# Attention of a conv and attention hybrid: one ordered list of units per engine, router of the last chunks moved into the next batch, keys and values ahead of queries, four PSUM banks in one ring

## The edit

Each engine gets an ordered list of its own. A unit is a letter and a number: `T`, `K`, `V`, `Q` are the transposes and projections, `D` the sums, `z` and `w` the normalizer, `o`, `x`, `r` a chunk's output, norm and router; on VectorE the norm of a half is split into `n` and `b`, the normalizer into `z` (frees the bank) and `g` (reciprocal and split), the router into `r` and `s`, the sums into `D` and `E`. A `+` marks a unit of the next batch, a `-` one of the batch before. So the norm transpose and router of chunks 6 and 7 (`x6`, `x7`, `r5` to `r7`) run among the next batch's steps, and a chunk's `x` on TensorE stands two or three chunks of `o` behind its own. Keys and values now stand ahead of queries. The loop over pairs of batches is gone; the periods are written out, and waits are on constants. The two pairs of banks become one ring of four, taken in the order of TensorE's list. The buffer of finished rows (`xrow`) has six places instead of four.

```diff
-        RB = 4
+        RB = 6
...
-        psA = [ctx.enter_context(nc.psum_tensor(f"qA{i}", [P, 512], F32)) for i in range(2)]
-        psZ = [ctx.enter_context(nc.psum_tensor(f"qZ{i}", [P, 512], F32)) for i in range(2)]
+        ring = [ctx.enter_context(nc.psum_tensor(f"qR{i}", [P, 512], F32)) for i in range(4)]
         psO = [ctx.enter_context(nc.psum_tensor(f"qO{i}", [P, 512], F32)) for i in range(2)]
         psT = [ctx.enter_context(nc.psum_tensor(f"qT{i}", [P, 512], F32)) for i in range(2)]
...
-        after, at = {}, 0
-        for key, count in ((("o", 0), 1), (("o", 1), 2), (("w", 5), 2), (("o", 2), 3), (("x", 0), 3), (("o", 3), 2), (("x", 1), 3), (("o", 4), 2), (("x", 2), 2),
-                           (("o", 5), 3), (("x", 3), 3)):
-            after[key] = stepsA[at:at + count]
...
-        def walk(engine, stage_a, stage_p, stage_b, before=None):
...
+        PE_ORDER = """o0 x6- r5- o1 T0_0+ T1_0+ T2_0+ T3_0+ x7- r6- K0_0+ w4 K1_0+ w5 V0_0+ o2 w6 V1_0+ w7 r7- Q0_0+ Q1_0+ o3 Q2_0+ x0 Q3_0+ o4
+                      T0_1+ T1_1+ T2_1+ T3_1+ x1 r0 K0_1+ o5 K1_1+ x2 r1 V0_1+ V1_1+ Q0_1+ o6 D+ Q1_1+ x3 r2 Q2_1+ z0+ o7 Q3_1+ x4 r3
+                      z1+ w0+ w1+ w2+ w3+ x5 r4""".split()
+        ACT_ORDER = """x6- e4- T0_0+ T1_0+ T2_0+ T3_0+ e5- x7- K0_0+ K1_0+ e6- Q0_0+ Q1_0+ e7- Q2_0+ x0 Q3_0+ T0_1+ T1_1+ T2_1+ T3_1+ x1 K0_1+ e0
+                       K1_1+ x2 Q0_1+ e1 Q1_1+ x3 Q2_1+ e2 Q3_1+ x4 e3 x5""".split()
+        DVE_ORDER = """n0+ o0 x7- b0+ s4- r5- o1 x0 T0_0+ T1_0+ T2_0+ T3_0+ s5- r6- K0_0+ w4 K1_0+ s6- w5 V0_0+ o2 x1 w6 V1_0+ w7 r7- Q0_0+ s7- Q1_0+ n1+
+                       o3 x2 Q2_0+ b1+ Q3_0+ o4 x3 T0_1+ T1_1+ T2_1+ T3_1+ r0 K0_1+ s0 o5 x4 K1_1+ r1 V0_1+ V1_1+ D+ s1 Q0_1+ o6 x5 E+ Q1_1+ r2 Q2_1+ s2 z0+ g0+
+                       o7 x6 Q3_1+ r3 s3 z1+ w0+ w1+ w2+ w3+ g1+ r4""".split()
+        POOL_ORDER = "n0+ o0 o1 o2 n1+ o3 o4 o5 o6 o7".split()
+        SP_ORDER = "o0 x7- s4- o1 s5- s6- o2 s7- o3 o4 x3 s0 o5 s1 o6 s2 o7 s3".split()
+
+        def periods(order):
+
+            for x in order:
+                if x[-1] == "+":
+                    yield 0, x[:-1]
+            for t in range(NB):
+                for x in order:
+                    if x[-1] == "+":
+                        if t + 1 < NB:
+                            yield t + 1, x[:-1]
+                    elif x[-1] == "-":
+                        if t:
+                            yield t - 1, x[:-1]
+                    else:
+                        yield t, x
+            for x in order:
+                if x[-1] == "-":
+                    yield NB - 1, x[:-1]
...
+        RING = 4
+        ring_at = {u: i for i, u in enumerate(u for u in periods(PE_ORDER) if u[1][0] in "TKVQDzw")}
+        ring_units = list(ring_at)
...
+        def prev(count, engine, t, name, c, step=1):
+
+            if c >= step:
+                count.wait(engine, t, f"{name}{c-step}")
+            else:
+                count.wait(engine, t, f"{name}{c-step+NC8}", 1)
+
+        def bank(t, x):
+            return ring[ring_at[t, x] % RING]
...
+                def free(t, x):
+
+                    i = ring_at[t, x] - RING
+                    if i < 0:
                         return
...
+                    t, x = ring_units[i]
+                    count, event = {"T": (dveA, "hl"), "K": (dveA, "fK"), "Q": (dveA, "fQ"), "V": (dveA, "v"), "D": (dveP, "kd"), "z": (dveZ, "ze"), "w": (dveY, "y")}[x[0]]
+                    count.wait(pe, t, event + x[1:])
+
+                for t, x in periods(PE_ORDER):
+                    p = t % 2
+                    if x[0] in "TKVQ":
+                        m, h = int(x[1]), int(x[3])
+                        free(t, x)
+                        out = bank(t, x)
+                        if x[0] == "T":
+                            if m == 0:
+                                dveA.wait(pe, t, f"hb{h}")
+                            for c in range(CH):
+                                mm = nc.tensor.transpose(out[:, c * P:(c + 1) * P], hb[:, c, m * P:(m + 1) * P], consts["ident"][:, :])
+                        else:
+                            if x[:2] == "K0":
+                                dveA.wait(pe, t, f"hl{KC-1}_{h}")
+                            n = slice((m + {"Q": 0, "K": 4, "V": 6}[x[0]]) * P, (m + 1 + {"Q": 0, "K": 4, "V": 6}[x[0]]) * P)
...
+                    elif x[0] == "z":
+                        h = int(x[1])
+                        dveP.wait(pe, t, "kb")
+                        dveA.wait(pe, t, f"fQ{KC-1}_{h}")
+                        free(t, x)
                         for k in range(KC):
...
+                    if x[0] == "n":
+                        h = int(x[1])
+                        v.wait_ge(tb_in[p][h], (t // 2 + 1) * 16)
+                        dveA.wait(v, t, "mv0") if h else dveA.wait(v, t, "mv1", 1)
                         for c in range(CH):
                             ins = nc.vector.bn_stats(st6[:, c, :], tb[:, p, h * CH + c, :])
...
+                        dveA.inc(ins, f"st{h}")
+                        dveA.wait(v, t, f"st{h}")
+                        dveA.wait(v, t, "hb0") if h else dveA.wait(v, t, "hb1", 1)
                         settle(v, spare[1])
+                        dveA.inc(ins, f"mv{h}")
+                    elif x[0] == "b":
+                        h = int(x[1])
+                        poolA.wait(v, t, f"rs{h}")
+                        dveA.wait(v, t, f"mv{h}")
+                        peU.wait(v, t, f"T{KC-1}_0") if h else peU.wait(v, t, f"T{KC-1}_1", 1)
                         for c in range(CH):
                             ins = nc.vector.tensor_scalar(hb[:, c, :], tb[:, p, h * CH + c, :], mv[:, c, 0:1], rs[:, c, 1:2], ALU.subtract, ALU.mult)
...
+                    elif x[0] == "z":
+                        h = int(x[1])
+                        peZ.wait(v, t, x)
+                        dveZ.inc(nc.vector.tensor_scalar(zr[:, :], bank(t, x)[0:HQ, :], 1e-6, None, ALU.add), f"ze{h}")
+                    elif x[0] == "g":
+                        h = int(x[1])
+                        dveZ.wait(v, t, f"ze{h}")
+                        dveZ.inc(nc.vector.reciprocal(zr[:, :], zr[:, :]), f"zr{h}")
+                        dveZ.wait(v, t, f"zr{h}")
+                        peW.wait(v, t, f"w{KC-1}") if h else peW.wait(v, t, f"w{2*KC-1}", 1)
+                        dveZ.inc(nc.vector.tensor_copy(zh[:, :], zr[:, :]), f"zh{h}")
+                        dveZ.wait(v, t, f"zh{h}")
+                        dveZ.inc(nc.vector.tensor_tensor(zl[:, :], zr[:, :], zh[:, :].bitcast(F32), ALU.subtract), f"zl{h}")
...
+                    elif x[0] == "x":
+                        c = int(x[1])
+                        poolB.wait(v, t, f"rs{c}")
+                        g = t * NC8 + c
+                        v.wait_ge(row_out[g % RB], (g // RB + 1) * 16)
+                        dveX.inc(nc.vector.tensor_scalar(xrow[:, g % RB, 0:C], tb[:, p, c], mv1[:, c % 4, 0:1], rs1[:, c % 4, 1:2], ALU.subtract, ALU.mult), f"xn{c}")
+                    elif x[0] == "r":
```

More of the change, by code:

```diff
@@ L1067, in attention @@
         p_out = sem("p_out")
[L1069 to L1088, removed]
@@ new lines, in events @@
+        def events(order, **per):
+            out = []
+            for t, x in periods(order):
+                if t == 0:
+                    out += [f"{e}{x[1:]}" for e in per.get(x[0], "").split()]
+            return out
+        RING = 4
+        ring_at = {u: i for i, u in enumerate(u for u in periods(PE_ORDER) if u[1][0] in "TKVQDzw")}
+        ring_units = list(ring_at)
+        peU = Count(sem("pe_qu"), events(PE_ORDER, T="T", K="K", V="V", Q="Q"))
+        peD, peZ, peW = Count(sem("pe_qd"), ["D"]), Count(sem("pe_qz"), ["z0", "z1"]), Count(sem("pe_qw"), [f"w{i}" for i in range(2 * KC)])
@@ new lines, in attention @@
+        peO, peX, peR = (Count(sem(f"pe_q{x}"), [f"{x}{c}" for c in range(NC8)]) for x in "oxr")
+        actA = Count(sem("act_qa"), events(ACT_ORDER, T="hT", K="nK eK", Q="nQ eQ"))
+        actX, actE = Count(sem("act_qx"), [f"xT{c}" for c in range(NC8)]), Count(sem("act_qe"), [f"ex{c}" for c in range(NC8)])
+        dveA = Count(sem("dve_qa"), events(DVE_ORDER, n="st mv", b="hb", T="hl", K="cK fK", Q="cQ fQ", V="v"))
+        dveP = Count(sem("dve_qp"), "kk0 kk1 kd kb wop".split())
+        dveZ = Count(sem("dve_qz"), [f"{x}{h}" for h in range(2) for x in ("ze", "zr", "zh", "zl")])
@@ new lines, in attention @@
+        dveY = Count(sem("dve_qy"), [f"y{i}" for i in range(2 * KC)])
+        dveO = Count(sem("dve_qo"), [f"{x}{c}" for c in range(NC8) for x in ("t2_", "st_", "mv_")])
+        dveX = Count(sem("dve_qx"), [f"xn{c}" for c in range(NC8)])
+        dveR = Count(sem("dve_qr"), [f"{x}{c}" for c in range(NC8) for x in ("lg", "mx", "nm")])
+        dveS = Count(sem("dve_qs"), [f"{x}{c}" for c in range(NC8) for x in ("rc", "pr", "pa")])
+        poolA = Count(sem("pool_qa"), [f"{x}{h}" for h in range(2) for x in ("ve", "rs")])
```

(185 more changed lines are left out.)

250 lines of the change are left out of this document (47 added, 203 removed).

## What the kernel has to compute

```python
def reference(x, ...):
...
    x = x + _L0_conv_ref(_gn(x), ...)          # layer 0
    t = _to_tokens(x)                          # (8, 1024, 512)
    t = t + _L1_attn_ref(_ln_t(t), g, wq, wk, wv, wo)
    t = t + _L1_ffn_ref(_ln_t(t), ...)         # router of 32 experts, 256 tokens each
    return _from_tokens(t, x)

def _L1_attn_ref(x, g, wq, wk, wv, wo):        # 8 heads of 64, 4 key/value heads
    h = _rmsnorm(x, g)
    q = (h @ wq.T).reshape(B, S, 8, 64) * scale
    k = (h @ wk.T).reshape(B, S, 4, 64) * scale
    v = (h @ wv.T).reshape(B, S, 4, 64)
    k, v = repeated for two query heads each
    Q, K = _phi(q), _phi(k)                    # max(elu(.), -0.99) + 1
    KV = sum over tokens of K * v              # one number per head and channel
    K_sum = sum over tokens of K
    Z = einsum('bhsd,bhd->bhs', Q, K_sum)
    Y = Q * KV / (Z + 1e-06)
    return Y @ wo.T
```

## Where the time went without the edit

| | |
|---|---|
| time, median of 3 runs | 4949.49 us (4948.03 to 4950.68) |
| the profiled execution's own time | 4953.32 us |
| its span in the profile | 4951.5 us |
| mean granted clock of TensorE, share of full | 0.911 |
| TensorE matmul busy (PE) | 4145.6 us, 84% |
| weight load (PEld) | 2906.2 us, 59% |
| VectorE (DVE) | 2848.0 us, 58% |
| ScalarE (ACT) | 1700.9 us, 34% |
| GpSimd (POOL) | 938.2 us, 19% |

### Its profile

The page is one execution under the profiler, slowest core; times in us unless marked ns, Lnnn a source line. Parts: engine busy times, 40 slices in busy tenths (PEclk is TensorE's granted clock), DMA queues, the critical chain, the costliest instruction groups (busy, mean ns, idle before and its releaser), DMA issues. The chain is left out here.

```text
span 4951.5 us, 57221 instructions
## 1 busy us (share of the span) xinstructions
PE 4145.6 (84%) x19160; PEld 2906.2 (59%) x19160; DVE 2848.0 (58%) x5096; ACT 1700.9 (34%) x2714; POOL 938.2 (19%) x1049
## 2 busy tenths in 40 slices
PE   2799999999999999999577778778761599999998
PEld 1566666666666666666344455445531377777776
DVE  5577766666777766666344444444447455555553
ACT  1344444444444444443211112111100244444443
POOL 3122222222222222222100000000010222222221
PEclk9799999999999999999787888778875799999999
DMA  8222222222222222221201101111010355555553
GB/s 300 102 86 96 83 93 95 90 99 89 97 96 85 99 89 92 99 86 61 79 18 42 50 32 44 40 46 48 24 70 15 98 148 144 145 146 156 156 153 80
DMA packets 162241, 454.20 MB, mean 92 GB/s; under 512 B 21752, under 2 KB 24136, under 8 KB 161568
## 3 DMA queue, kind: packets, MB, share of 16 engines
q1 hardware_dynamic: 143536, 401.94, 23.6%
q0 software_dynamic: 18416, 48.55, 4.6%
HBM read 371.48 MB, written 79.44 MB: 91 GB/s over the span
## 5 line engine op out<-in xcount | busy, mean ns | idle before, releaser
L596 PE MATMUL ring<-xnh,wt 128*128 128x512 f32 x1152 | 487.8, 423 | 12.6 <-ACT xnh L743 6.5
L597 PE MATMUL ring<-xnl,wt 128*128 128x512 f32 x1152 | 461.1, 400 | 0.0
L598 PE MATMUL ring<-xnh,wt 128*128 128x512 f32 x1152 | 460.9, 400 | 0.0
L706 PE MATMUL ring<-wcf,yb 128*128 128x512 f32 x1024 | 456.9, 599 | 0.0
L970 DVE TENSOR_TENSOR es<-es,gm 128x512 f32<-128x512 f32 x256 | 252.9, 993 | 315.9 <-ACT es L803 315.9
L932 DVE SCALAR_TENSOR_TENSOR cv<-raw,cw,cv 128x512 f32<-128x512 f32 x432 | 354.7, 821 | 93.4 <-ACT cv L779 77.9
L1857 ACT CAST wdh<-wdr 128x1024 fp32r<-128x1024 f32 x176 | 184.2, 1048 | 472.6 <-PE psD L1842 286.4
L1927 DVE TENSOR_TENSOR wdl<-wdr,wdh 128x1024 fp32r<-128x1024 f32 x176 | 215.3, 1225 | 177.9 <-ACT wdh L1857 177.7
L706 PEld LDWEIGHTS ring<-wcf,yb 128*128 128x128 f32 x1024 | 190.4, 191 | 215.3 <-issue 215.3
L1955 DVE TENSOR_TENSOR al<-av,ah 128x512 fp32r<-128x512 f32 (+1 forms) x176 | 121.9, 693 | 325.3 <-ACT ah L1874 325.2
L596 PEld LDWEIGHTS ring<-xnh,wt 128*128 128x128 f32 x1152 | 223.4, 194 | 117.7 <-issue 43.6
(11 more groups left out here) (308 smaller groups left out, 8341.7 us busy)
## 6 DMA issues: line engine op xcount, KB each, us to landing
wt<-win_split SPq DMA_DIRECT2D x288, 512.0 KB, 3.3
wdr<-in_w_down SPq DMA_DIRECT2D x176, 512.0 KB, 3.8
wur<-in_w_up SPq DMA_DIRECT2D x32, 682.5 KB, 4.8
rows<-xrow SPq DMA_DIRECT2D x64, 272.0 KB, 2.1
gx<-in_x_ch SPq DMA_DIRECT2D x8, 2048.0 KB, 14.5
xc<-in_x_ch SPq DMA_DIRECT2D x16, 1024.0 KB, 5.0
xres<-in_x_tok SPq DMA_DIRECT2D x64, 256.0 KB, 3.7
tokens<-xres SPq DMA_DIRECT2D x64, 256.0 KB, 2.1
```

The source lines that it names most:

```text
L596: nc.tensor.matmul(out[:, :], wt[:, s, 0, q], xnh[:, i, :], start=(i == 0), stop=False)
L597: nc.tensor.matmul(out[:, :], wt[:, s, 0, q], xnl[:, i, :], start=False, stop=False)
L598: mm = nc.tensor.matmul(out[:, :], wt[:, s, 1, q], xnh[:, i, :], start=False, stop=(i == KC - 1))
L706: mm = nc.tensor.matmul(out[:, :], yb[:, d, :], wcf[:, d, :], start=(d == 0), stop=(d == NZ - 1))
```

## On the chip

The kernel now needs 6.9% less time.

The changed kernel takes 4606.73 us (median of 4 runs, 4603.82 to 4609.69), the kernel before 4949.62 us (4 runs, 4948.03 to 4950.68). The ratio is 0.9308, 95% interval 0.9291 to 0.9324: about 343 us less. The forecast was 4740 us with a range of 4630 to 4840; the direction was right, the gain 1.6 times as large as forecast.

A forecast was written before the change was run, and what follows sets the result against it. The prediction took TensorE in the attention, stopped by waits for VectorE, as the bound: 4949 less 170 us of waits and 40 us for the clock gives 4739, called 4740 us, between 4630 and 4840.

The forecast's parts named there:

- the term for the clock: TensorE in the attention: with fewer gaps, part of the time at the lower clock level comes back, estimated at 40 us.
- the term for the waits: TensorE's four waits in the attention: 287.9 us in all, 227 us removable, 170 us saved.
- TensorE sets the pace of the attention: Attention: in a typical stretch of 123 us TensorE is busy 94.27 us, VectorE only 57.40; its stops are in the waits.
- Each unit moves two or three chunks behind its producer: Attention lists: units that stopped TensorE move two or three chunks behind their producers; of 287.9 us of waits, 227 removable.
- A quarter of the removable waits comes back: Attention: a quarter of 227 us returns as new waits, VectorE being about 70% busy with an in-order list; 170 us saved.
- Straight code in place of the loop counts nothing: Loops written out as straight code: left at zero in the forecast sum.
- Strongest rival: Attention: seven in-order lists couple badly, late producers hold VectorE and bank releases; 320 us cost, about 5040 us; slower 0.05.

## Looking back

### Why the gain was larger than forecast

The stage is the attention, from TensorE's first transpose of a normed half to the last transpose of the router's probabilities; idle is its length less TensorE's busy time.

The main cause of the measured gain is the new order of the lists, and in it above all the place of one VectorE instruction. Before, the norm of an output chunk, whose statistics had been taken two outputs earlier, stood in VectorE's list behind the evacuation of the projection that TensorE had only just finished; the chunk's transpose, next in TensorE's list, waited for it, 200.6 us in 64 waits. With that norm alone moved behind the next chunk's output, and everything else as before, the wait was 35.5 us and the kernel took 4781.7 us against 4953.5, half of the gain. With that norm alone put back in the changed kernel the wait was 175.1 us and the time 4842.1 us against 4606.7. The gain came in two forms: of the 345.8 us that the stage lost, 220.5 were idle time and 125.3 were the same products at a higher clock.

The forecast was 133 us too high. Some 85 of that is the term for the clock and some 50 the term for the waits, and it looked for the cause of the largest wait in the wrong list.

Point by point:

- *TensorE sets the pace of the attention, and its waits for VectorE are what can go.* Right. In the stage its idle time fell from 289.2 to 68.7 us, while VectorE's busy time hardly moved (582.6 to 564.8 us).
- *Each unit moves two or three chunks behind its producer, so TensorE no longer stops at it.* Not what removed the largest wait. In TensorE's list the chunk's transpose stood two outputs behind its own before, too. With TensorE's list untouched and the norm moved in VectorE's, the wait fell from 200.6 to 35.5 us; with TensorE's list as changed and the norm late in VectorE's, it was 175.1 us. The wait hung on the norm's place in VectorE's list.
- *A quarter of the removable waits comes back because VectorE's list is in order too, and the last batch's waits stay: 170 us saved of 227.* Mis-sized: 220.5 us of idle time went. The waits of the last batch were held to be unavoidable since nothing of a next batch lies between its chunks, but the wait for the normed chunk is gone there too. VectorE did become busier, 62% of the stage (564.8 of 917.8 us), against the 70% that was put on it. The 70% does not come out of the numbers of before: in a stage shorter by the forecast's own 210 us, its 582.6 us would be 55%. What came back is small: 24.3 us more than before in front of the first projection of a half (27.3 against 3.0), 9.6 us more for the normed halves (20.7 against 11.1), and 12.8 us in front of the normalizer.
- *The clock gives back 40 us.* This is the step that failed most: busy time fell by 125.3 us. Before, 328.0 us of TensorE's busy time in the stage lay at the lower level of its clock (granted 0.50 of full speed, a projection pass of 0.63 us instead of 0.40), after, 86.2 us; half of the difference is 121 us. The estimate set 40 us beside a mean clock of 0.79 without counting how much work lay at the lower level.
- *Straight code in place of the loop counts nothing.* Not tried alone, so open. Written-out periods, the ring of four and six row places together, with the old order, took 4898.2 us, 55 us less than before.
- *Strongest rival: in-order lists couple badly and VectorE holds bank releases back.* It did not come about with four banks. With two banks in the ring part of it did: the kernel took 4690.0 us, 83 us more, and TensorE waited for banks to be evacuated (32.9 and 26.1 us).

How the parts share the gain can't be written as a sum, since they depend on each other. The early norm is worth 172 us in the kernel before and 235 us in the changed one. Straight code, the ring of four and the six places together are worth 55 us with the old order. The 83 us lost with a ring of two are no part of the gain, since the kernel before had four banks too, in two pairs; what one ring gives over two pairs was not tried by itself. Keys and values ahead of queries are worth about 27 us (4633.5 us with queries first). The router of the last chunks in the next batch, the split of the normalizer and of the half's norm into two units, and the six places were not tried one by one, so what each of them gives stays open.

An idle microsecond had different prices. With the norm late there were 64 waits of 2.7 us in the mean and 125 us more idle time than in the changed kernel; 318.7 us of busy time lay at the lower level, and busy time was 117 us longer. With VectorE slowed by repeated evacuations, in one run, 131 us more idle time, most of it in 16 waits of 7.6 us, left 142.7 us of busy time there, and busy time was 29 us longer. In that run nearly half of the time at the lower level (117 of 259 us) was itself idle, where a low clock costs nothing; with the norm late it was 19 of 337 us. The two runs differ in the place of their waits as well as in length and number, and which of these decides was not tried.

The Trainium skill, on its page "TensorE: Matmul & The Clock Gate" (Terms), puts the penalty at about the time at the lower level times one less the granted share, here one half. These traces agree only if the idle part is left out: before, the stage had 447.9 us at the lower level, which by that sentence would be an estimated 224 us, whereas 328.0 us of it was work, worth 164. Between the two kernels that sentence gives 176 us and the work alone 121, where busy time fell by 125.3.

### What to carry to other kernels

When engines walk their lists in order, an instruction belongs in its list where its operands are ready, not where its consumer's list has it. Look for a wait on an instruction whose own operands had long been there, and move that one first: here it alone gave half of the gain. A shared list for all engines ties the two places together; separate lists are what lets them part. When many short waits go, count the clock as well: sum the busy time that lies at the lower level, and count half of it as the most that the clock can give back.

### What was not expected of the hardware

In these runs idle time spread over many short waits cost more than about as much idle time in fewer, longer ones: 117 us of longer products against 29 us, for 125 and 131 us of idle time. And the clock accounts for all of the change in TensorE's busy time that these traces can resolve: over eight kernels with the same products, busy time less half of the busy time at the lower level was 805.2 to 812.8 us, while busy time itself was 849.1 to 974.4.
